# An eight-layer hybrid model: convolution taps read from PSUM, weight folds on TensorE, and one half of the sequence sent ahead

### What does this kernel compute?

```python
# state-space layer, on layernorm(x)
projected = einsum('bld,cd->blc', hidden_states, in_proj_w)        # 512 channels
xp = pad(projected, ((0, 0), (3, 0), (0, 0)))
y = conv_bias
for k in range(4):
    y = y + conv_weight[:, k] * xp[:, k:k + L, :]
X = silu(y).reshape(batch, L, 8, 64)
gate = sigmoid(einsum('bld,cd->blc', hidden_states, gate_proj_w))
dt = softplus(einsum('blhp,hp->blh', X, dt_w) + dt_b)
a = exp(dt[..., None] * -exp(A_log));  u = dt[..., None] * B * X
s = diag_ssm_scan(a, u)                                            # s[t] = a[t] s[t-1] + u[t]
out = einsum('blc,dc->bld', (C * s + D * X).reshape(...) * gate, out_proj_w)

# feed-forward layer; fwht is the normalized Walsh-Hadamard transform
x = fwht(x * SU_ug) / 64
x_up = x @ W_up.T * (Wscale_ug[:1024] * 64)
x_gate = x @ W_gate.T * (Wscale_ug[1024:] * 64)
x = fwht(silu(x_gate) * x_up * SU_dp) / 64
out = x @ W_down.T * (Wscale_dp * 64)

# local attention: 4 query groups of 8 heads of 8 dimensions, all 512 keys
probs = softmax(einsum('bsqhd,bthd->bqhst', qh, kh) / sqrt(8))
a_dot = einsum('bqhst,bthd->bsqhd', probs, vh)
sigma_q = elu(q);  a_mem = sigma_q @ memory / (sigma_q @ memory_norm)
out = a_dot * (1 - sigmoid(memory_weight)) + a_mem * sigmoid(memory_weight)
```

### What does the change do?

The convolution's taps are added by VectorE straight from the PSUM bank of the projection, where ScalarE had copied the projection to a padded SBUF buffer first; the projection runs half by half. The butterfly between the two row tiles of the wide weights goes from GpSimd to TensorE, as two accumulated products (with the Hadamard matrix and its negative); the scale of their columns goes into the hidden layer's activation and product, and the scale of the down weights into their evacuation on VectorE. The folds of the down weights and a small product for a later layer leave the state-space stage and stand among the feed-forward stages. The first half's feed-forward layer runs before the second's, and the first half's queries and keys are split and stacked while the second half is in the feed-forward layer. The loads are reordered, sigmoids become tanh, and three products with zeros run before the first transposes. The list of early maxima is empty for local attention, as it was before.

```diff
-SPLIT = 4
+SPLIT = {4: 4, 6: 4}
...
-    return ORDER[m][0] in (4, 6) and m < span(m)[0] + SPLIT
+    return m < span(m)[0] + SPLIT.get(ORDER[m][0], 0)
...
+def first_half_ahead():
+
+    def parts(s, what, *names):
+        return [(name, 2, s, what) for name in names or LEVELS]
+
+    def early(a, b):
+        return [("early", n) for n in range(a, b) if split(n)]
+
+    return [("nT", 1, 0), ("hid", 1, 0, 0), ("nT", 1, 1), ("fold_down", 2), ("hid", 1, 0, 1), ("fold_down", 3), ("hid", 1, 0, 2),
+            ("wo_a",), ("hid", 1, 0, 3), ("hid", 1, 1, 0), ("down", 1, 0), ("hid", 1, 1, 1), ("added", 1, 0), ("stats", 2, 0),
+            ("norm", 2, 0), ("hid", 1, 1, 2), ("nT", 2, 0), ("projection", 2, 0, "k"), ("projection", 2, 0, "q"),
+            *parts(0, "k", "rest"), *parts(0, "q", "rest"), ("hid", 1, 1, 3), *parts(0, "k", "second", "parted"),
+            *parts(0, "q", "second", "parted"), ("values", 2, 0), *[("elu", 2, 0, i) for i in range(ELU_PARTS)],
+            ("down", 1, 1), ("added", 1, 1), ("stats", 2, 1), *early(0, 1), ("norm", 2, 1), *early(1, 4), ("nT", 2, 1),
+            ("projection", 2, 1, "k"), *early(4, 5), *parts(1, "k", "rest"), ("projection", 2, 1, "q"), *early(5, 6),
+            *parts(1, "k", "second", "parted"), ("memory", 2, 0), *early(6, 8), *parts(1, "q"), ("values", 2, 1)]
...
 def make_plan():
     plan = [(name, 0, s) for s in range(HALVES) for name in ("stats", "norm")]
     plan += [("nT", 0, s) for s in range(HALVES)] + [("ssm", 0)]
-    plan += merged(onward(0, 0), onward(0, 1), 10, apart=True)
+    plan += [(name, 1, s) for name in ("stats", "norm") for s in range(HALVES)]
+    plan += [("fold_down", i) for i in range(HALVES)]
...
     for g, (a, b) in enumerate(SPANS):
         if g == 0:
-            plan += [("elu", 2, 0, i) for i in range(ELU_PARTS)] + [("memory", 2, 0)]
-        plan += [("early", n) for n in range(a, a + SPLIT) if split(n)]
-        plan += [("ahead", n) for n in range(a, a + LEAD)] + [("remembered", 2, 0)] * (g == 0)
+            plan += [("remembered", 2, 0)]
+        else:
+            plan += [("early", n) for n in range(a, b) if split(n)]
+        plan += [("ahead", n) for n in range(a, a + LEAD)]
...
         score = [bank(f"score{i}", [P, 2, T]) for i in range(2)]
         single = [bank(f"row{i}", [P, T]) for i in range(3)]
         pv = bank("pv", [P, T])
+        conv_banks = [(b, b.t[:, :]) for b in single] + [(score[1], score[1].t[:, 1, :])]
+
+        def fold_bank(n):
+            return (single[0], pv)[n % 2]
...
-        folds = [(w, k) for w in range(2) for k in range(DK)]
+        folds = [(w, k, n) for w in range(2) for k in range(DK) for n in range(2)]
...
+                def fold_wide(i):
+
+                    w, k, n = folds[i]
+                    b, cols = fold_bank(i), slice(n * T, n * T + T)
                     b.wait_free(pe)
-                    pe.wait_ge(*butterfly.at(("ug", w)))
-                    for n in range(2):
-                        last = nc.tensor.matmul(b.t[:, n, :], had[:, :], src[:, k, n * T:n * T + T], start=True, stop=True)
-                    last.then_inc(*b.fill(("fold", w, k), "act"))
+                    product(b.t[:, :], [(had[:, :], stage_ug[:, w, 0, cols]),
+                                        ((had, had_minus)[k][:, :], stage_ug[:, w, 1, cols])])\
+                        .then_inc(*b.fill(("fold", i), "act"))
 
                 def fold_down(i):
 
-                    b = score[1]
+                    b = ring("fold_down", i)
                     b.wait_free(pe)
                     pe.wait_ge(*butterfly.at("down"))
-                    for n in range(2):
-                        j = 4 * i + 2 * n
-                        last = nc.tensor.matmul(b.t[:, n, :], had[:, :], down_w[0][:, j:j + 2, :].rearrange("p j d -> p (j d)"),
-                                                start=True, stop=True)
-                    last.then_inc(*b.fill(("fold_down", i), "act"))
+                    nc.tensor.matmul(b.t[:, :], had[:, :], down_w[0][:, 2 * i:2 * i + 2, :].rearrange("p j d -> p (j d)"),
+                                     start=True, stop=True).then_inc(*b.fill(("fold_down", i), "dve"))
...
                 def ssm(l):
+
                     pe.wait_ge(*ssm_w_in.at("all"))
                     for s in range(HALVES):
                         pe.wait_ge(*ring("nT", l, s).act.at(("nT", l, s)))
-                    for c in range(CT):
-                        b = single[(c + 2) % 3]
-                        b.wait_free(pe)
-                        product(b.t[:, :], [(ssm_in[:, k, c * P:c * P + P], nT[:, k, :]) for k in range(DK)])\
-                            .then_inc(*b.fill(("ssm_x", c), "act"))
-                    for c in range(CT):
+                        for c in range(CT):
+                            b, dst = conv_banks[c]
+                            if s == 0:
+                                b.wait_free(pe)
+                            last = product(dst[:, tokens(s)], [(ssm_in[:, k, c * P:c * P + P], nT[:, k, tokens(s)]) for k in range(DK)])
+                            if s == HALVES - 1:
+                                last.then_inc(*b.fill(("ssm_x", c), "dve"))
+
...
+                    pe.wait_ge(*ssm_gate_in.at("all"))
+                    gate(0)
+                    pe.wait_ge(*vec_in.at("vec"))
+                    to_dt(0)
+                    gate(1)
+                    to_dt(1)
+                    gate(2)
+                    to_dt(2)
+                    to_dt(3)
+                    gate(3)
+                    pe.wait_ge(*fold_in.at("all"))
+                    pe.wait_ge(*ssm_dve.at("signs"))
+                    fold_wide(0)
+                    fold_wide(1)
+                    pe.wait_ge(*late_in.at("all"))
                     pe.wait_ge(*dt_ready.at(l))
...
+                            if c == CT - 1 and t % 2 == 1:
+                                last.then_inc(*out_bank.fill(("out", l, t // 2), "dve"))
+
+                    to_heads(0)
+                    to_heads(1)
+                    fold_wide(2)
+                    fold_wide(3)
+                    to_heads(2)
+                    to_out(0)
+                    fold_wide(4)
+                    to_heads(3)
+                    to_out(1)
+                    fold_wide(5)
+                    to_out(2)
+                    to_out(3)
+                    fold_wide(6)
+                    fold_wide(7)
...
                     if l == 0:
+                        if s == 0:
+                            nc.vector.memset(rest[:, 0, :], 0.0).then_inc(*zeros_set.next("zeros"))
                         dve.wait_ge(*x_in[s].at("x"))
+                    if l == 1:
+                        b = score[0]
+                        dve.wait_ge(*b.filled.at(("out", 0, s)))
+                        drain(b, nc.vector.tensor_tensor(x[:, tiles(s), :], x[:, tiles(s), :],
+                                                         b.t[:, s, :].rearrange("p (t d) -> p t d", t=HT), ALU.add))
...
+                    if MIXED[l] == "ffn":
+                        for c in range(2):
+                            ts = slice(c * H, c * H + H)
+                            last = nc.vector.scalar_tensor_tensor(hidden[s][:, 2 * j + c, :], b.t[:, 1, ts],
+                                                                  ff_scale[:, 0, 2 * j + c:2 * j + c + 1], gate[:, ts],
+                                                                  ALU.mult, ALU.mult)
+                        last.then_inc(*b.dve.next(("hid", l, s, j)))
+                        return
...
+                def fold_down(i):
+                    b = ring("fold_down", i)
+                    dve.wait_ge(*b.filled.at(("fold_down", i)))
+                    for j in range(2 * i, 2 * i + 2):
+                        last = nc.vector.scalar_tensor_tensor(down_w[0][:, j, :], b.t[:, j % 2 * D:j % 2 * D + D],
+                                                              ff_sign[:, DK + j:DK + j + 1], ff_out[:, :], ALU.mult, ALU.mult)
+                    last.then_inc(*b.dve.next(("fold_down", i)))
+                    dve.wait_ge(b.dve.sem, b.dve.count)
...
+                    for c in range(CT):
+
+                        dve.wait_ge(*conv_tap.at(c))
+                        b, v = conv_banks[c]
+                        y = conv[:, c % 2, :]
+                        for k in range(TAPS - 2, -1, -1):
+                            d = TAPS - 1 - k
+                            last = nc.vector.scalar_tensor_tensor(y[:, d:], v[:, 0:T - d], conv_w[:, c, k:k + 1], y[:, d:],
+                                                                  ALU.mult, ALU.add)
+                            if k:
+                                link(last)
+                        last.then_inc(*b.dve.next(("ssm_x", c)))
                     dve.wait_ge(*prep_act.at("decay"))
-                    link(nc.vector.tensor_scalar(decay[:, :], decay[:, :], -1.0, None, op0=ALU.mult))
...
```

(152 more changed lines are left out.)

152 lines of the change are left out of this document (44 added, 108 removed).

### What did one profiled run look like?

The page is one execution under the profiler, slowest core; times in us unless marked ns, Lnnn a source line. Parts: engine busy times, 40 slices in busy tenths (PEclk is TensorE's granted clock), DMA queues, the critical chain, the costliest instruction groups (busy, mean ns, idle before and its releaser), DMA issues.

```text
span 809.5 us, 10562 instructions; the slowest of 8 cores (798.9 to 809.5 us)
## 1 busy us (share of the span) xinstructions
PE 649.0 (80%) x3964; PEld 374.3 (46%) x3964; DVE 422.0 (52%) x809; ACT 283.8 (35%) x449; POOL 165.5 (20%) x235
## 2 busy tenths in 40 slices
PE   4669798229999999966965979998996599844988
PEld 2216587102444448841433556645574144432556
DVE  3977525328988823456872442381222787444312
ACT  2362312003677771120643542044100067610610
POOL 1853703001345100120120131020001111230100
PEclk9857999555999999985997899979687599976999
DMA  8900001550010000084006005000200300144000
GB/s 257 326 10 1 0 1 21 66 59 2 2 56 3 2 2 1 0 162 74 2 2 78 2 2 65 14 2 11 50 0 11 49 2 3 24 53 43 3 1 13
DMA packets 25714, 29.86 MB, mean 37 GB/s; under 512 B 6216, under 2 KB 22088, under 8 KB 24896
## 3 DMA queue, kind: packets, MB, share of 16 engines
q1 hardware_dynamic: 24592, 26.70, 17.3%
q0 software_dynamic: 1072, 2.49, 1.9%
HBM read 14.68 MB, written 0.26 MB: 18 GB/s over the span
## 4 chain that ended last, share of the span: by engine, by line
PE 64%; DVE 14%; DMA 7%; SPq 4%; issue 4%; ACT 4%; POOL 2%; DVEq 0%; ACTq 0%; POOLq 0%
PE score L636 16%; PE pv L831 10%; PE score L807 9%; PE row L756 8%; PE row L636 7%; DVE peaks L1185 7%; DMA stacks<-part 6%; PE row L903 6%; SPq L617 4%; DVE exact L1275 2%; PE score L913 1%; PE row L842 1%; PE row L643 1%; PE score L978 1%; POOL stacks L1535 1%
## 5 line engine op out<-in xcount | busy, mean ns | idle before, releaser
L1185 DVE TENSOR_REDUCE peaks<-row 128x1 f32<-128x512 f32 (+3 forms) x352 | 201.8, 624 | 98.7 <-PE row L756 58.9
L1404 ACT ACTIVATE probs<-score 128x1024 f32<-128x1024 f32 (+1 forms) x168 | 165.2, 983 | 81.2 <-PE score L807 58.2
L756 PE MATMUL row<-stacks 96*128 96x512 bf16 (+3 forms) x352 | 124.8, 422 | 59.9 <-DMA stacks<-part 56.0
L636 PE MATMUL score<-nT,wide 128*128 128x256 f32 x432 | 111.3, 414 | 7.9 <-issue 4.9
L807 PE MATMUL score<-stacks 99*128 99x256 bf16 (+1 forms) x672 | 110.2, 281 | 1.6 <-DMA stacks<-peak_part 0.8
L831 PE MATMUL pv<-probs,values 128*17 128x256 f32 (+1 forms) x1344 | 103.7, 381 | 6.5 <-ACT oT L1425 5.1
L636 PEld LDWEIGHTS score<-nT,wide 128*128 128x128 f32 x432 | 86.9, 207 | 29.2 <-issue 17.3
L807 PEld LDWEIGHTS score<-stacks 99*128 99x128 bf16 x672 | 59.9, 101 | 56.9 <-issue 47.0
L756 PEld LDWEIGHTS row<-stacks 96*128 96x128 bf16 x352 | 36.1, 105 | 101.0 <-issue 49.3
L1535 POOL TENSOR_TENSOR peak_rest<-peak_rest,peak_part 8x128 f32<-8x128 f32 x44 | 18.3, 417 | 309.0 <-ACT peak_rest L1417 308.9
L1241 DVE SCALAR_TENSOR_TENSOR silu_g<-silu_g,score 128x512 f32<-128x512 f32 x28 | 19.3, 688 | 100.6 <-ACT silu_g L1434 100.6
(11 more groups left out here) (173 smaller groups left out, 767.5 us busy)
## 6 DMA issues: line engine op xcount, KB each, us to landing
stacks<-part SPq DMA_DIRECT2D x81, 128.0 KB
stacks<-peak_part SPq DMA_DIRECT2D x132, 2.0 KB
stacks<-in_ff_ug SPq DMA_DIRECT2D x1, 2048.0 KB, 10.4
stacks<-part POOLq DMA_DIRECT2D x15, 128.0 KB, 5.7
probs<-in_ff_scale SPq DMA_DIRECT2D x1, 1024.0 KB, 12.3
stacks<-in_ff_down SPq DMA_DIRECT2D x1, 1024.0 KB, 15.6
wide<-in_mod_in SPq DMA_DIRECT2D x1, 1024.0 KB, 13.0
wide<-in_mod_up SPq DMA_DIRECT2D x1, 1024.0 KB, 15.3
```

The costliest lines, as they stand in the source:

```text
L636: last = nc.tensor.matmul(dst, w, v, start=i == 0, stop=i == len(pairs) - 1)
L756: last = nc.tensor.matmul(b.t[:, 0:keys - k0], queries(l, s, g)[0:STACK, h, t * P:t * P + P], keys_of(l)[0:STACK, head_of_keys(kind, h), k ...
L1185: ins = nc.vector.tensor_reduce(peaks[:, m // 4 % 2, h % 4, t:t + 1], b.t[:, 0:keys], AX.X, ALU.max, negate=True)
L1404: nc.scalar.activation(probs[:, n % 2, :, q0:], b.t[:, :, :].rearrange("p a (b t) -> p (a b) t", b=2)[:, :, q0:], ACT.Exp, scale=(8.0 if M ...
```

### How fast was the old version?

| | us |
|---|---|
| three timed runs | 809.81, 812.26, 813.35 (median 812.26) |
| profiled execution, slowest core (core 4) | 809.5 |
| profiled execution, the other cores | 798.9 to 802.1 |
| PE busy of the slowest core | 649.0 (80%) |
| DVE busy | 422.0 (52%) |
| ACT busy | 283.8 (35%) |
| POOL busy | 165.5 (20%) |

### What happened to the run time?

Faster: a run takes 4.6% less time than it did.

The kernel after took 781.4 us (median of 4 runs, 768.8 to 790.0) beside 812.8 us before (the three runs named above and one of 822.4); the ratio is 0.954, with a 95% interval of 0.946 to 0.963, which is 37 us of 812. The medians are of all runs, the ratios of those in the faster of the chip's two states alone, which is why the medians differ by only 31 us. In a later session the same kernel gave 784.0 beside 813.4 us, ratio 0.960 (0.955 to 0.965), which is 33 us. The profiled execution has a span of 766.7 us on its slowest core (core 7); the others take 760.4 to 765.2 us. PE is now busy 633.5 us (83%), DVE 403.4, ACT 282.0 and POOL 139.7 us.

The account below looks back on a forecast made before the run. Up to the first row maxima, VectorE, TensorE and stacking DMAs were taken to bound the kernel in turn. Terms: -25 (earlier layer start) + 12 (given back) - 30 (stack wait) - 2 = -45 us, giving 767 us, range 752 to 788.

Parts of the forecast that it names:

- the three places: Before local attention's first row maxima: VectorE in the taps, TensorE in the feed-forward layer, DMAs stacking queries and keys; change acts on all.
- Taps: State-space stage: twelve VectorE operations reading PSUM at 0.75 us, 9 to 10 us with links, about 14 us gained.
- the copies and the projection by halves: State-space stage, at the taps: 2 us more gained, on top of the 14 us.
- Chain behind the taps: Between taps and addition to x: VectorE and ScalarE chain, stretched by folds and a small product on TensorE, 9 us less.
- Start of the feed-forward layer: End of the state-space stage: the feed-forward layer starts at about 62 instead of 87.4 us.
- Given back inside the layer: Feed-forward layer: folds and projections put among its products, and stalls behind VectorE, cost about 12 us.
- The wait for stacks: Before the first row maxima: TensorE's wait for stacked queries and keys keeps 10 us, and 30 us are saved.
- the second half's queries: DMA queue before attention: queued ahead of the first maxima's rows, they cost some 3 of the 30 us saved.
- Behind the first scores: After local attention's first row maxima: what follows is only shifted, with no further gain or loss.
- The way to be slower: Folds and feed-forward layer: TensorE stays at its lower clock, 56 us more, 823 us; slower had chance 0.04.

### Why was the prediction right, and where its sum was off?

The prediction was faster, 767 us, with a range of 752 to 788; the kernel took 781 us and 0.954 of the time before. The direction and the three places were right, the gain was overrated: 45 us forecast, 31 by the medians, 37 by the ratio, and 33 by the ratio of the second session.

**The main cause, outright.** Two gains add up. The first is that the state-space stage delivers 24 us earlier, and most of that is the taps: before, VectorE's twelve tap operations, with both inputs in SBUF, took 24.1 us: 2.33 us for the first three, ahead of GpSimd's butterflies, but 8.38 us for the last three, beside them. Reading the projection from PSUM, the twelve take 9.0 us with GpSimd at work all the time. With the taps put back on SBUF copies, and nothing else, they took 1.54 to 1.71 us each and ended at 35 to 36 us instead of 24 to 27; with GpSimd held back as well, the same operations on the same buffers took 0.751 us. So it is neither the copies nor SBUF itself, but the two engines taking turns. The Trainium skill, on the page "SBUF — State Buffer", in the section "Who interferes with whom", says that a VectorE instruction with two SBUF inputs contends with a GpSimd instruction that reads SBUF, and that one with at most one SBUF input does not, outside VectorE's 2-port modes; the traces agree for the taps, 1.71 us against 0.75. The second gain is the order: with the old order put back alone, the stretch from the start of the feed-forward layer to the first row maxima was 98.4 to 100.7 us. The new order, in a kernel that differs from the changed one only in that the second half's query stacks are issued later, took 79.2 to 80.3 us on the same chip, both at a granted clock of 0.81 (0.78 on two cores of the old order). The first half's stacks land while TensorE is in the second half's feed-forward layer, and only the second half's keys remain before the maxima.

**Taps, 14 us forecast, 15.1 measured.** The step went by a single operation with a PSUM source that ran at 0.75 us in the middle of a GpSimd instruction, in another loop. That row carried over. The 2 us forecast beside it, for the copies and the projection by halves, came to 0.4 us at the start of the first tap.

**Chain behind the taps, 9 us forecast, 6.9 measured** (end of the taps to the end of the addition to x: 38.7 us before, 31.8 after). The forecast laid it to folds and a small product in TensorE's queue, and no run shows that. Two other things changed in the chain. Before, GpSimd worked on behind the taps till 49.6 us, and beside it VectorE's operations of 8 x 512 took 1.57 and 2.78 us; after, GpSimd is done at 30.6 us and such operations take 0.41 to 0.73. And TensorE's granted clock was 0.67 and 0.50 before, where it is 1.00 after. Windows of 45 to 62 us, before and then after (start and end, length, busy us and count of TensorE, its loads, VectorE, ScalarE and GpSimd, granted clock, DMA share, GB/s):

```profile
45.00:55.00 10.00, 4.63 (x5) 1.68 (x6) 7.54 (x7) 9.35 (x13) 5.20 (x3) 0.67 0.00 0
55.00:62.00 7.00, 7.00 (x9) 2.31 (x8) 4.80 (x6) 2.29 (x4) 1.67 (x1) 0.50 0.00 0
```

```profile
45.00:55.00 10.00, 10.00 (x36) 6.43 (x36) 7.18 (x10) 3.79 (x6) 0.00 (x0) 1.00 0.00 1
55.00:62.00 7.00, 7.00 (x23) 3.87 (x22) 5.48 (x16) 1.38 (x2) 2.55 (x4) 1.00 0.00 0
```

With the wide weights' butterfly back on GpSimd, and half the fold products on TensorE, both came back: 1.63 us for an operation of 8 x 512, a clock of 0.62 from 45 to 55 us on the same core, and a chain of 37.3 us in the mean, against 32.6 with the change and 38.5 before. So most of this gain goes with GpSimd's work leaving the chain; how much of it is turns and how much the clock, no run separates.

**Start of the feed-forward layer, 62 us forecast, 63.3 measured. Given back inside the layer, 12 us forecast, 11.5 measured** (43.9 us before, 55.4 after): the last two down folds and the small product (3.0 us of TensorE, from their rows), the first half's projections at a granted clock of 0.54 (5.4 us) and stalls.

**The wait for stacks, 30 us forecast, 27.3 measured at the first maxima and 21.6 at the first scores: the term that was mis-sized.** The wait proper shrank as forecast, from 36.7 us after the second half's projections to 5.8 us. But the way from the last down product to the end of these projections grew from 9.1 to 12.7 us: the addition to x stands behind the first half's ELU in VectorE's queue, TensorE idles 5.57 us for it and what follows it, and then projects at a granted clock of 0.54 (5.34 us for the twelve instructions that took 3.00 at 1.00). And the first scores, for which the forecast named 3 us, lost 5.7: the three rows of maxima of the first heads were issued at 144.9 us behind nine query stacks in the same queue. The chain of waits of the changed kernel shows it (start, length, what):

```profile
144.86 0.68 SPq L1745
145.54 0.04 issue
145.58 0.65 SPq L1745
146.24 0.04 issue
146.28 9.54 DMA stacks<-peak_part
155.82 0.05 issue
155.86 1.04 PE score L842 x4
```

With those stacks issued later, and nothing else changed, the scores came 13.05 us after the maxima, as in the kernel before, and waited for no DMA. The Trainium skill, on the page "DMA: Bandwidth & Descriptors", in the section "Queues, rings and completion order", says that each DMA engine takes the descriptors of one ring in order; the traces agree, 9.54 us from the last of the three issues to landing behind the stacks, against no wait without them.

**The sum itself** had two slips. It took 2 us for the copies and the projection by halves twice, once inside the 25 us of the earlier start; and it took the whole 30 us of the wait, though its text counts 3 of these as lost to the second half's queries. Without the first the forecast would have been 769 us, without both 772.

**Behind the first scores** the forecast expected nothing, and the profiles leave it open. In the means of all cores the first scores come 33.0 us earlier and the spans are 37.9 us shorter, so nearly 5 us more; in the second profile of the changed kernel the two are 32.0 and 32.5 us. The granted clock does come back sooner. Before:

```profile
195.00:200.00 5.00, 5.00 (x25) 1.75 (x21) 2.33 (x5) 2.68 (x5) 1.11 (x3) 0.50 0.02 4
200.00:205.00 5.00, 5.00 (x46) 2.25 (x45) 4.81 (x10) 3.37 (x7) 0.42 (x1) 0.98 0.01 2
```

After:

```profile
155.00:160.00 5.00, 4.14 (x20) 1.80 (x20) 2.22 (x4) 2.05 (x2) 0.00 (x0) 0.50 0.00 0
160.00:165.00 5.00, 5.00 (x43) 2.12 (x35) 3.43 (x7) 2.86 (x5) 1.12 (x3) 0.84 0.02 4
```

These are windows as above. The scores begin at 190.1 and 155.9 us, and by an estimate from these windows the clock is back 10 us later before, 6 us later after. What that is worth was not tried.

**The way to be slower** was that TensorE stays at its lower clock through folds and layer, for 56 us more. No profile shows that. The nearest is a granted clock of 0.81 there, on one chip, with the query stacks issued late: the layer then began some 6 us later and took 63.6 us instead of 55.4. The kernel before was slower on that chip too (840.5 us), and the ratio of that altered kernel was 0.954 (0.931 to 0.976).

### What carries over to other kernels?

Where VectorE runs beside GpSimd, count the SBUF inputs of its operations: an accumulation that reads its second input from the PSUM bank where it already lies saves the copy, and above all the turns, which here made 0.75 us into 1.5 to 2.8. The count is not the whole rule: a `TENSOR_SCALAR` with one SBUF input took 2.61 us beside GpSimd and 0.41 without it. When half of the work is sent ahead to hide its transfers, ask what the other half's transfers will now stand in front of: small rows that the next stage waits for should not queue behind bulk that is needed much later. And moving work from GpSimd to TensorE gains only what the freed engine was holding up; here, once the taps read PSUM, moving the wide butterfly was worth 3.4 us at the start of the feed-forward layer and 2.4 at the first scores, and the total was too noisy to show it.

### What did the runs show of the hardware?

The granted clock of TensorE differed between executions for the same stretch, 70 to 100 us: 0.94 to 1.00 in the two profiles of the changed kernel, and a steady 0.81 (0.78 on two cores), between the two usual levels, on most or all cores of three altered kernels on one chip (with the old order, with late query stacks, with the taps on SBUF). It also differed between cores of one die in one execution: with the taps on SBUF, cores 0 and 1 began the layer at 75 us with clock 1.00 in it, and cores 2 and 3 at 78 to 80 us with 0.81; with the wide butterfly back on GpSimd, on another chip, cores 4 and 5 had 1.00 and cores 6 and 7 had 0.81. The Trainium skill, on the page "TensorE: Matmul & The Clock Gate", in the section "Seeing it yourself", knows such a level, 13/16, as a current limit that takes a whole die; the level agrees with 0.81, the whole die does not, and no run here shows the cause. Positions in a trace were therefore compared only between cores with the same clock.

Turn-taking costs both sides: GpSimd's instruction of 512 columns took 1.34 us beside taps that read PSUM and 1.54 to 1.60 us beside taps that read SBUF.
